# Attention scores from two float32r parts of q and k, two heads on the two halves of the array, batches unrolled

### What is the reference?

```python
xn = _layernorm(x)                                  # over the 128 features
q, k, v = split_heads(xn @ Wq), ...                 # 16 heads of 8
v_r = jnp.einsum('bhnd,sd->bhns', v, rope)
scores = softmax(jnp.einsum('bhnd,bhmd->bhnm', q, k) / jnp.sqrt(8))
out = jnp.einsum('bhnm,bhms->bhns', scores, v_r)
out = jnp.einsum('bhnt,ts->bhns', out, rope)
attn = out.transpose(0, 2, 1, 3).reshape(B, T, D) @ Wo + bo
h1 = xg @ W1[g].T + b1[g]; ffn = h1 @ W2[g].T + b2[g]   # xg: xn by batch, g = 0..7
return x + attn + ffn
```

### Which lines change?

The q and k are split into two float32r parts: the first is the value rounded to float32r, the second what is left. That makes 2 x 2 x 8 = 32 rows for the products in place of 72, plus one row for an `m` tile and three for an `e` tile. Heads with an even number lie on partitions 0 and up, heads with an odd number on partitions 64 and up, and the order of tiles is such that an `e` tile and the `m` tile behind it lie on different halves. The maxima are split in two float32r parts. ScalarE makes one evacuation of q and of k in place of two, GpSimd makes two operations for each split in place of three. Each stack is loaded by two DMAs and each set of maxima by two. A helper's wait of the sync queue is moved into `store_u`. The loop over the middle batches is unrolled on all engines.

```diff
@@ -43,11 +44,18 @@
 GH = 4
 NG = H // GH
 FC = 512 // P
-NP3 = 3
-ROWS = NP3 * NP3 * HD
-MAX_ROW = 96
+
+
+
+NP = 2
+ROWS = NP * NP * HD
+
+
+HALF = P // 2
+M_ROWS = ROWS + 1
+E_ROWS = ROWS + 1 + NP
+NPAIR = H // 2
 EPS = 1e-5
-ONES_PAIR = float(np.array([0x3F803F80], np.uint32).view(np.float32)[0])
 
 TILES = H * C
 ROUND = 3
...
@@ -116,18 +123,15 @@
         xnT = sb("xnT", [P, T], F32)
 
         qk_f = sb("qk_f", [P, 2, T], F32)
-        qk_r = sb("qk_r", [P, 2, T], F32)
-        parts = sb("parts", [P, 2, NP3, T], BF16)
-        q_stack = sb("q_stack", [P, NG, GH, T], BF16)
-        k_stack = sb("k_stack", [P, NG, GH, T], BF16)
+        parts = sb("parts", [P, 2, NP, T], F32R)
+        q_stack = sb("q_stack", [P, NPAIR, T], F32R)
+        k_stack = sb("k_stack", [P, NPAIR, T], F32R)
         v_stage = sb("v_stage", [P, C, H, HD], F32)
         v_ones = sb("v_ones", [P, C, H, 32], F32)
 
         negmax = sb("negmax", [P, 2, GH * C], F32)
-        zero16 = sb("zero16", [P, GH * C], F32)
-        max_r = sb("max_r", [P, GH * C], F32)
-        max_parts = sb("max_parts", [P, 2, P // (GH * C), GH * C], BF16)
-        max_rows = sb("max_rows", [NP3 * GH * C, P], BF16)
+        max_parts = sb("max_parts", [P, 2, P // (GH * C * NP), 2, NP, GH * C // 2], F32R)
+        max_rows = sb("max_rows", [NP * GH * C, P], F32)
         probs = sb("probs", [P, 2, GH, C, T], F32)
 
         u_sb = sb("u_sb", [P, NG, T], F32)
...
@@ -142,8 +146,8 @@
         rden_t = sb("rden_t", [P, 2, C, GH], F32)
 
 
-        q_dram = nc.dram_tensor("q_scratch", [H, HD, NP3, NP3, T], BF16).ap()
-        k_dram = nc.dram_tensor("k_scratch", [H, HD, NP3, NP3, T], BF16).ap()
+        q_dram = nc.dram_tensor("q_scratch", [H, HD, NP, NP, T], F32).ap()
+        k_dram = nc.dram_tensor("k_scratch", [H, HD, NP, NP, T], F32).ap()
         u_dram = nc.dram_tensor("u_scratch", [H, HD + 1, T], F32).ap()
         r_dram = nc.dram_tensor("r_scratch", [H, T], F32).ap()
 
...
@@ -190,6 +194,24 @@
 
         block = ctx.enter_context(nc.Block())
 
+        def head_chunk(quarter, n):
+
+
+
+            at = 4 * quarter + n
+            return 2 * (at // 8) + at % 2, at % 8 // 2
+
+        def m_head_chunk(quarter, n):
+
+            i, c = head_chunk(quarter, n)
+            return i ^ 1, c
+
+        def rows(stack, i, g, count):
+            return stack[HALF * (i % 2):HALF * (i % 2) + count, 2 * g + i // 2, :]
+
+        def max_column(i, c):
+            return GH * C // 2 * (i % 2) + C * (i // 2) + c
+
         def tile_bank(r, tile):
 
             return (r * TILES + tile) % ROUND
...
@@ -274,18 +296,19 @@
                 if not (isinstance(count, int) and count < 1):
                     pe.wait_ge(done, count)
 
-            def m_tile(b, r, g, i, c):
-
-                tile = GH * C * g + C * i + c
+            def m_tile(b, r, g, quarter, n):
+
+                tile = GH * C * g + C * quarter + n
+                i, c = m_head_chunk(quarter, n)
                 free_bank(m_done, b, tile)
-                nc.tensor.matmul(ps_m[:, tile_bank(r, tile), :], q_stack[0:MAX_ROW, g, i, c * P:(c + 1) * P],
-                                 k_stack[0:MAX_ROW, g, i, :], start=True, stop=True).then_inc(m_ready, 1)
+                nc.tensor.matmul(ps_m[:, tile_bank(r, tile), :], rows(q_stack, i, g, M_ROWS)[:, c * P:(c + 1) * P],
+                                 rows(k_stack, i, g, M_ROWS), start=True, stop=True).then_inc(m_ready, 1)
 
             def e_tile(b, r, g, i, c, tile):
 
                 free_bank(e_done, b, tile)
-                nc.tensor.matmul(ps_e[:, tile_bank(r, tile), :], k_stack[:, g, i, c * P:(c + 1) * P],
-                                 q_stack[:, g, i, :], start=True, stop=True).then_inc(e_ready, 1)
+                nc.tensor.matmul(ps_e[:, tile_bank(r, tile), :], rows(k_stack, i, g, E_ROWS)[:, c * P:(c + 1) * P],
+                                 rows(q_stack, i, g, E_ROWS), start=True, stop=True).then_inc(e_ready, 1)
 
             def pv_chunk(G, g, c):
 
...
@@ -473,9 +497,8 @@
             job_project(ps_side[:, :], side_mm, wk_sb)
             pe.wait_ge(start_act, 9)
             batch(0, 0, "first")
-            with pe.Fori(1, B - ROUND, ROUND) as b:
-                for n in range(ROUND):
-                    batch(b + n, (1 + n) % ROUND, "middle")
+            for b in range(1, B - 1):
+                batch(b, b % ROUND, "middle")
             batch(B - 1, (B - 1) % ROUND, "last")
 
             last_pv(C - 1)
...
@@ -507,8 +530,8 @@
                 last.then_inc(side_evac, 1)
 
             def evac_qk(b, index, o):
-                act.wait_ge(scratch_w, 96 * b)
-                evac(index, [(qk_f[:, o, :], ps_side[:, :]), (parts[:, o, 0, :], ps_side[:, :])])
+                act.wait_ge(scratch_w, 64 * b)
+                evac(index, [(qk_f[:, o, :], ps_side[:, :])])
 
             def evac_v(b, index):
                 act.wait_ge(v_copied, 4 * b)
...
@@ -810,27 +825,21 @@
         def _(pool):
             def split_qk(count, o):
 
-                nc.gpsimd.tensor_tensor(parts[:, o, 1, :], qk_f[:, o, :], parts[:, o, 0, :],
+                nc.gpsimd.tensor_tensor(parts[:, o, 0, :], qk_f[:, o, :], ones[:, 0:1].to_broadcast([P, T]),
+                                        ALU.mult).then_inc(qk_split, 1)
+                pool.wait_ge(qk_split, count + 1)
+                nc.gpsimd.tensor_tensor(parts[:, o, 1, :], qk_f[:, o, :], parts[:, o, 0, :].bitcast(F32),
                                         ALU.subtract).then_inc(qk_split, 1)
-                nc.gpsimd.tensor_tensor(qk_r[:, o, :], qk_f[:, o, :], parts[:, o, 0, :],
-                                        ALU.subtract).then_inc(qk_split, 1)
-                pool.wait_ge(qk_split, count + 2)
-                nc.gpsimd.tensor_tensor(parts[:, o, 2, :], qk_r[:, o, :], parts[:, o, 1, :],
-                                        ALU.subtract).then_inc(qk_split, 1)
 
             def split_max(G, parity):
 
                 pool.wait_ge(m_done, 16 * G + 16)
-                nc.gpsimd.tensor_tensor(max_parts[:, parity, 0, :], negmax[:, parity, :], zero16[:, :],
-                                        ALU.add).then_inc(max_split, 1)
-                pool.wait_ge(max_split, 4 * G + 1)
-                nc.gpsimd.tensor_tensor(max_parts[:, parity, 1, :], negmax[:, parity, :], max_parts[:, parity, 0, :],
-                                        ALU.subtract).then_inc(max_split, 1)
...
@@ -932,8 +941,10 @@
         def _(sp):
             def load_rows(stack, scratch, g):
 
-                sp.dma_start(stack[0:ROWS, g, :, :], scratch[GH * g:GH * g + GH].rearrange("h d a e t -> (d a e) h t")
-                             ).then_inc(stack_in[g], 16)
+                heads_of = scratch.rearrange("(n o) d a e t -> o (d a e) n t", o=2)
+                for o in range(2):
+                    sp.dma_start(stack[HALF * o:HALF * o + ROWS, 2 * g:2 * g + 2, :].bitcast(F32),
+                                 heads_of[o, :, 2 * g:2 * g + 2, :]).then_inc(stack_in[g], 16)
 
             def load_stack(g):
                 load_rows(q_stack, q_dram, g)
...
             def store_q(h0, h1, done):
 
-                for e in range(NP3):
+                for e in range(NP):
                     sp.dma_start(q_dram[h0:h1, :, :, e, :].rearrange("h d a t -> (h d) a t"),
-                                 parts[h0 * HD:h1 * HD, 0, :, :]).then_inc(done, 16)
+                                 parts[h0 * HD:h1 * HD, 0, :, :].bitcast(F32)).then_inc(done, 16)
 
             def store_k(h0, h1, done):
 
-                for a in range(NP3):
+                for a in range(NP):
                     sp.dma_start(k_dram[h0:h1, :, a, :, :].rearrange("h d e t -> (h d) e t"),
-                                 parts[h0 * HD:h1 * HD, 1, :, :]).then_inc(done, 16)
+                                 parts[h0 * HD:h1 * HD, 1, :, :].bitcast(F32)).then_inc(done, 16)
 
             def store_max(index, g):
                 sp.wait_ge(side_evac, index + 1)
-                sp.dma_start(q_stack[MAX_ROW:MAX_ROW + NP3, g, :, :].rearrange("a i (c t) -> a (i c) t", c=C),
-                             max_rows[:, :]).then_inc(max_in[g], 16)
-
-            def store_u(b, g):
+                for o in range(2):
+                    sp.dma_start(q_stack[HALF * o + M_ROWS:HALF * o + E_ROWS, 2 * g:2 * g + 2, :].rearrange(
+                        "k n (c t) -> k (n c) t", c=C).bitcast(F32),
+                                 max_rows[GH * C * o:GH * C * (o + 1), :]).then_inc(max_in[g], 16)
+
+            def store_u(b, g, behind_heads=False):
                 sp.wait_ge(u_done, 4 * b + (g + 1))
+                if behind_heads:
+                    sp.wait_ge(heads_in, 16 * b)
+                    sp.wait_ge(den_in, 16 * b)
                 for j in range(GH):
                     sp.dma_start(u_dram[GH * g + j, :, :], u_sb[32 * j:32 * j + HD + 1, g, :]).then_inc(u_out[g], 16)
 
```

(79 more changed lines are left out.)

41 lines of the change are left out of this document (14 added, 27 removed).

### Where does the old version spend its time?

The page is one execution under the profiler, slowest core; times in us unless marked ns, Lnnn a source line. Parts: engine busy times, 40 slices in busy tenths (PEclk is TensorE's granted clock), DMA queues, the critical chain, the costliest instruction groups (busy, mean ns, idle before and its releaser), DMA issues.

```text
span 470.3 us, 8997 instructions
## 1 busy us (share of the span) xinstructions
PE 437.6 (93%) x2464; PEld 168.0 (36%) x2507; DVE 360.9 (77%) x666; ACT 326.8 (69%) x671; POOL 128.7 (27%) x234
## 2 busy tenths in 40 slices
PE   5578999999999999999994999999999999999996
PEld 3343333334333333334331333433433343422322
DVE  4799989977888788877883668887788878888602
ACT  4304876786768867787773687778777886778783
POOL 5225721253023421163020341206211351200010
PEclk8769999999999999999998799999999999999999
DMA  5677441255324553346234054243622554230101
GB/s 177 189 225 188 180 128 48 64 158 174 85 84 109 208 135 85 83 146 186 83 81 107 31 184 129 83 126 120 184 73 75 141 196 112 81 81 7 29 24 47
DMA packets 54052, 54.62 MB, mean 116 GB/s; under 512 B 7136, under 2 KB 46464, under 8 KB 54000
## 3 DMA queue, kind: packets, MB, share of 16 engines
q1 hardware_dynamic: 54000, 54.00, 39.7%
HBM read 30.33 MB, written 23.27 MB: 114 GB/s over the span
## 4 chain that ended last, share of the span: by engine, by line
PE 83%; DVE 9%; issue 4%; ACT 3%; DMA 1%; POOL 0%; DVEq 0%; ACTq 0%; POOLq 0%
PE ps_u L297 25%; PE ps_m L281 23%; PE ps_e L287 22%; DVE negmax L659 4%; PE ps_side L239 4%; PE ps_side L236 3%; ACT probs L535 2%; PE ps_side L253 1%; PE ps_side L227 1%; DVE stats L638 1%; DVE xn L759 1%; DVE xn L651 1%; PE ps_m L306 1%; DMA x_all<-in_x 1%; PE ps_m L236 0%
## 5 line engine op out<-in xcount | busy, mean ns | idle before, releaser
L659 DVE TENSOR_REDUCE negmax<-ps_m 128x1 f32<-128x512 f32 x512 | 317.4, 682 | 69.2 <-PE ps_m L281 69.1
L535 ACT ACTIVATE probs<-ps_e 128x512 f32<-128x512 f32 x512 | 270.6, 602 | 69.4 <-PE ps_e L287 54.4
L281 PE MATMUL ps_m<-k_stack,q_stack 96*128 96x512 bf16 x512 | 197.1, 387 | 17.2 <-DMA k_stack<-k_scratch 5.9
L287 PE MATMUL ps_e<-q_stack,k_stack 128*128 128x512 bf16 x469 | 178.0, 383 | 4.1 <-issue 2.5
L297 PE MATMUL ps_u<-probs,v_ones 128*32 128x512 f32 x992 | 133.6, 611 | 0.1
L287 PEld LDWEIGHTS ps_e<-q_stack,k_stack 128*128 128x128 bf16 x512 | 49.3, 98 | 163.6 <-ACT probs L535 86.5
L281 PEld LDWEIGHTS ps_m<-k_stack,q_stack 96*128 96x128 bf16 x512 | 50.2, 98 | 62.1 <-DVE negmax L659 25.5
L824 POOL TENSOR_TENSOR max_parts<-negmax,zero 128x16 bf16<-128x16 f32 x32 | 7.0, 220 | 195.5 <-DVE negmax L659 195.5
L531 ACT ACTIVATE u_sb<-ps_u 128x512 f32<-128x512 f32 x31 | 18.5, 597 | 26.0 <-PE ps_u L297 26.0
L297 PEld LDWEIGHTS ps_u<-probs,v_ones 128*32 128x32 f32 x992 | 19.6, 108 | 43.6 <-issue 29.5
L813 POOL TENSOR_TENSOR parts<-qk_f,parts 128x512 bf16<-128x512 f32 x14 | 16.2, 1154 | 27.7 <-ACT parts L506 27.7
(11 more groups left out here) (110 smaller groups left out, 269.9 us busy)
## 6 DMA issues: line engine op xcount, KB each, us to landing
q_stack<-q_scratch SPq DMA_DIRECT2D x32, 288.0 KB
k_stack<-k_scratch SPq DMA_DIRECT2D x32, 288.0 KB
q_scratch<-parts SPq DMA_DIRECT2D x21, 384.0 KB, 3.5
k_scratch<-parts SPq DMA_DIRECT2D x21, 384.0 KB, 3.0
w_sb<-in_w SPq DMA_DIRECT2D x16, 256.0 KB, 5.0
u_scratch<-u_sb SPq DMA_DIRECT2D x112, 18.0 KB
heads<-u_scratch SPq DMA_DIRECT2D x7, 256.0 KB, 4.4
rden_all<-r_scratch SPq DMA_DIRECT2D x7, 256.0 KB, 3.2
```

Source lines behind the costliest of these rows:

```text
L281: nc.tensor.matmul(ps_m[:, tile_bank(r, tile), :], q_stack[0:MAX_ROW, g, i, c * P:(c + 1) * P], k_stack[0:MAX_ROW, g, i, :], start=True, s ...
L287: nc.tensor.matmul(ps_e[:, tile_bank(r, tile), :], k_stack[:, g, i, c * P:(c + 1) * P], q_stack[:, g, i, :], start=True, stop=True).then_i ...
L535: nc.scalar.activation(probs[:, s % 2, i, c, :], ps_e[:, tile_bank(r, tile), :], ACT.Exp, scale=float(HD) ** -0.5).then_inc(e_done, 1)
L659: nc.vector.tensor_reduce(negmax[:, g % 2, C * i + c:C * i + c + 1], ps_m[:, tile_bank(r, tile), :], AX_X, ALU.max, negate=True).then_inc( ...
```

### How long did it take before?

| | before |
|---|---|
| time, median of 3 runs | 472.31 us (471.82 to 472.55) |
| span of the profiled execution | 470.3 us |
| TensorE matmuls busy | 437.6 us (93%) |
| VectorE busy | 360.9 us (77%) |
| ScalarE busy | 326.8 us (69%) |
| GpSimd busy | 128.7 us (27%) |
| instructions | 8997 |
| HBM read, written | 30.33 MB, 23.27 MB |

### What was expected?

TensorE was taken to bound the kernel's middle, then VectorE. Nearly 6 us over 7 batches, about 40 us, plus some 5 us for the loop's turn made about 45 us less than 472.3: 428 us, range 412 to 470.

### Faster or slower?

Slower: a run takes 4.6% more time than it did.

The changed kernel takes 494.06 us (median of 4 runs, 492.28 to 495.8) against 472.43 us before: 1.0458 times as long (95% interval 1.0421 to 1.0494), 21.6 us slower.

What follows compares the result with a forecast made beforehand.

Steps and rivals of the forecast that it cites:

- Two steps of the sum: Nearly 6 us less a batch over 7 batches, about 40 us, with VectorE's 41 us next; no term for the start.
- A pair was to take 0.25 us: Score and maximum matmul on different row halves: some 0.25 us a pair, not 0.44; TensorE about 39 us a batch.
- The guess on speed and overlap: In score and maximum pairs, float32r keeps bf16's 0.22 us a pass and the two array halves run at once.
- VectorE was to set the end: In each batch, VectorE's 41 us becomes the limit after TensorE's fall; with three banks and pv chunks between, 45 us.
- The loop's turn was to cost 5 us: At the middle batches' loop boundary, around 256 to 265 us, unrolling saves some 5 us of idle TensorE and lowered clock.
- The two rivals: Pairs stay at 0.44 us, only loop's turn won: about 465 us; float32r passes 0.5 us without overlap: about 750 us.

### Why was the prediction wrong?

The prediction said 428 us; it took 494.06 us, 4.6% more than before and outside the range of 412 to 470 us. The main cause of the measured slowdown is the start, which grew by 29.1 us up to the first normalisation of heads (164.8 us against 135.7), at least half of it because TensorE ran at half its clock there; the steady batches, which were to win, stayed as they were (52.2 us against 52.4). Two steps of the sum failed. It took nearly 6 us off each of 7 batches, about 40 us, by naming VectorE as the next limit, and a steady batch won 0.2 us. And it put the start and its clock at nothing, without a reason.

**The start was not looked at.** The sum treated every batch as a steady one at full clock. Three things happened before the first of them ended.

- TensorE ran at half its clock from about 33 to 95 us, where before the change it had left the half clock at 33 us. It is the largest single loss, by an estimate 17.5 us at least: 5.5 between the fourth maximum tile and the first score tile (22.5 us with extra matmuls and a high clock, 28.0 without), 9.2 from there to the first normalisation (90.7 us with 64 rows, 99.9 with 33 and 35), and 2.8 behind the last one, where in the profiled execution the clock fell once more (0.50 from 468 to 472 us). With extra bfloat16 matmuls between the tiles, nobody's input, the clock stayed at 1.00, the first normalisation came at 156.29 us and the kernel took 11.8 us less in spite of them (482.3 us); with 64 rows in each tile in place of 33 and 35, and not one instruction more, the clock rose 29 us earlier, the first normalisation came 10.3 us earlier, and the kernel took 479.2 us (one execution). The idle start is not the cause: with extra matmuls only ahead of the tiles the clock was up at 39 us and fell again at 45 us, and a start without the 9.9 us gap left it down until 106 us. The few rows are what keeps it down once pairs run, in float32r and in bfloat16 (with 64 rows it was up by 66 and 60 us, with 33 and 35 not before 94 and 86); what keeps it down in the maximum tiles before them is open. The first normalisation with 64 rows, then with the extra matmuls, after 164.77 us in the changed kernel:

```profile
154.51 1.28 POOL L876 TENSOR_TENSOR headsn<-heads,rden_all 128x512 f32<-128x512 f32 x1
```

```profile
156.29 1.28 POOL L901 TENSOR_TENSOR headsn<-heads,rden_all 128x512 f32<-128x512 f32 x1
```

By the Trainium skill (TensorE: Matmul & The Clock Gate, What's actually happening) the throttled state is the default and activity releases it. This trace agrees only if busy in the profile is not taken for active: at 31.00 us of 31.00 busy the clock stood at 0.50.

- The first projection began 9.5 us later (21.66 us against 12.13), the first maximum tile 6.8 us later, and the fourth, which waits for VectorE's first reduction, 9.4 us later (36.8 against 27.4). VectorE clears rows of q_stack in two memsets before it normalises, work that ScalarE did before the change, and GpSimd's clearing of k_stack, twice as long, runs beside the normalisation. The lines of the timeline after, then before:

```profile
2.21 3.47 DVE L774 MEMSET q_stack<- 32x4096 f32 x1 [0.91 <-issue]
...
6.59 3.47 DVE L774 MEMSET q_stack<- 32x4096 f32 x1 [0.91 <-issue]
...
12.93 7.28 DVE L781 TENSOR_SCALAR xn<-x_all,mv,rstd 128x128 f32<-128x128 f32 x4 [1.55 <-POOL rstd L864]
12.96 7.10 POOL L911 MEMSET k_stack<- 32x4096 f32 x2
```

```profile
6.51 4.18 DVE L759 TENSOR_SCALAR xn<-x_all,mv,rstd 128x128 f32<-128x128 f32 x4 [1.55 <-POOL rstd L855]
6.53 3.51 POOL L901 MEMSET k_stack<- 64x4096 f32 x1
```

The two memsets explain 6.4 us of the 9.5, and the four normalisations, 7.28 us beside 7.10 us of GpSimd in place of 4.18 beside 3.51, the other 3.1. With the rows given back to ScalarE the first projection began at 15.1 us, but the half clock then lasted until 106 us, and the first normalisation came only 0.7 us earlier. The kernel took 5.05 us less; of the 3.4 us between the profiled executions 2.7 lie behind the last normalisation, where the clock did not fall this time. So taking the late start away brought little while the half clock stayed.

- The rest of the start's loss is the maximum tiles themselves. One followed by a float32 matmul took 1.45 us and not 0.86, at the same half clock; in the run where the clock was up before them they took 0.85 us (39.31 to 40.16), where before the change VectorE's 0.6 us set the pace. How much of the 29.1 us is theirs at full clock was not separated; an estimate is about 5 us at most: the 29.1 and the 2.6 lost at the end, less the 9.4 of the late start and the 17.5 of the clock.

**A pair was to take 0.25 us, so that TensorE needed 39 us a batch.** The guess on speed and overlap was right: pairs start 0.24 to 0.33 us apart inside a run of pairs. What was missed are its edges. A float32r weight load takes 193 to 196 ns in the mean where the bfloat16 load took 98 (and a float32 load of 128 columns 191), and the first pair and the last one before pv are not hidden by anything. With the readers cut to half their columns, so that TensorE hardly waits for them (0.6 us for the exponentials in the whole run, in place of 20.2), four pairs took 1.48 us, 0.37 each, and a batch 47.9 us with TensorE busy 49.59 of 50 us. So TensorE's share fell from 52.4 to 47.9 us and not to 39. With bfloat16 in the same 33 and 35 rows a batch took 50.05 us in place of 52.2; so the type is worth 2.2 us a batch, and which part of it is the weight load was not separated. The Trainium skill (TensorE: Matmul & The Clock Gate, Weight-path perf modes) keeps fast weight loads for types other than float32; the durations agree with that if float32r counts as float32.

**VectorE was to set the end, 45 us a batch.** In the steady rounds that were read it did not. What stands between 47.9 and the measured 52.2 us is a round trip over the three banks: pv, a score tile, the first exponential, the fourth pair, pv again, 2.74 us in all, against 2.47 us with the short readers and 2.48 us of VectorE's four reductions. That it ends where four pairs at 0.44 us and pv ended before, 2.76 us, is a coincidence of two different limits.

**The loop's turn was to cost 5 us.** It cost twice that: unrolling alone brought 10.4 us (461.23 against 471.6 us). The idle stretch and the half clock behind it were read, the distance between batches on both sides of it was not. In the changed kernel this gain hides a loss of 32.8 us by the rest of the change.

**The two rivals** were 465 us, if only one of speed and overlap came, and 750 us, if float32r ran at the rate of a float32 pass with no overlap. Both speed and overlap came, so neither occurred. The slowdown came in a way that was not on the list.

### What carries over to other kernels?

Ask of every change to TensorE's work what it does to the clock while the pipeline fills, and read the granted clock of the start next to the busy share: matmuls with few rows looked 100% busy for 31 us here and ran at 1.2 GHz all the while. A small clearing given to another engine moved the first projection by 9.5 us: look at what each engine does before its first useful work. When TensorE gets faster between two consumers with few banks, write down the round trip through banks and fixed program order, and compare it with each engine's load, before a saving is counted. Measure a loop's boundary by the distance of the same operation on both sides of it.

### What did the runs show of the hardware?

- Once up, the clock stayed at 1.00 through the same 33 and 35 row pairs and pv matmuls that had left it at 0.50 for 31 us (windows 64 to 95 and 200 to 252 us). With extra matmuls up to the first pairs it stayed at 1.00 from 62.4 to 95 us. It fell at 45 us in one run, among maximum tiles and float32 matmuls, with no gap over 0.6 us, and in the last batch of the changed kernel (0.50 from 468 to 472 us) and of the bfloat16 one with 33 and 35 rows (0.50 from 444 to 448 us); it fell in no steady batch.
- Two float32r matmuls of 33 and 35 rows on the two halves of the rows start within 0.01 us of each other and end together, at 0.50 us each; a pair of them can follow 0.24 us later.
- GpSimd cleared 64 partitions of 4096 float32 elements in 3.51 us, and the same number of elements as two memsets of 32 partitions in 7.10 us: the length along a partition set the time, not the number of partitions. Four normalisations of 128x128 on VectorE took 7.28 us beside these two memsets, and four more 2.58 us beside GpSimd's later float32 products.
- A maximum tile on half of the rows and a float32 matmul on the whole array follow each other more slowly than two on the whole array, also in bfloat16: 1.26 us, with 33 rows and with 64, against 0.86 for the two at half clock.
